# Splitting the 64-column matmuls of a convolution's first layer into two 32-column tiles

## The chip, the cores and the metric

The kernel runs on one core of one Trainium2 chip. The metric is the device time of one execution in microseconds (us), lower is better.

## What is computed

The input x has 16 images of 512 channels and 32 x 32 pixels, in float32. Two stages follow each other.

```python
# first stage: 32 small models, each on 16 of the 512 channels
perception = concat([x] + [x shifted by (r, c) for the 8 neighbours])     # 9 * 512 channels
per_g = perception.reshape(b, 32, 144, h, w)                              # 144 of them for each model
hdn = relu(einsum('bmchw,mdc->bmdhw', per_g, w1) + b1)                    # 144 -> 64
dx  = einsum('bmdhw,mcd->bmchw', hdn, w2) + b2                            # 64 -> 16
x1  = x + dx
# second stage: attention over the 1024 pixels of an image
theta, phi, g = 1x1 convolutions of x1, 512 -> 128
attn = softmax(theta @ phi)                                               # 1024 x 1024
z = batchnorm(w_w @ (attn @ g))                                           # 128 -> 512
out = z + x1
```

## The kernel before

**First stage.** The models are taken in 16 pairs; four pairs make a group, and a group with one half of the image (16 of the 32 rows, 512 pixels) makes a slot. An image has eight slots of four pairs. A slot has three kinds of TensorE work, all in plain float32, where each matmul leaves two records of LDWEIGHTS and two of MATMUL in the trace:

- `hidden_main` (L424): for each pair, two matmuls with 128 of the 144 inputs, one for each model of the pair (`which`). A model's 64 hidden units are 64 columns of the array, so the two models of a pair stand side by side: one writes partitions 0 to 63 of a PSUM bank, the other 64 to 127. The profile names the shape 128*64: 128 rows, 64 columns.
- `hidden_left` (L440): the remaining 32 inputs, eight matmuls a slot, 32 rows and 64 columns each, which add to the same banks.
- `dx` (L451): the second layer, one matmul for each pair with 128 rows (two models of 64 hidden units) and 32 columns (two models of 16 channels), four side by side in one bank.

The relu on ScalarE (L634) moves a pair's bank to `hidden` and so frees the bank for a later pair (`await_bank`: semaphore `hidden_ready`). The relu of slot s waits for `dx` of slot s - 2, which reads the same half of `hidden`. VectorE's `sum_x1` (L764) adds `dx` and x into x1, and the next `dx` waits for it (`x1_ready`), since all of them use one bank.

**Second stage.** Projections (L467 to L469), scores (L482 to L484), attention (L497 to L499) and output (L511 to L517) are matmuls of 128 rows and 128 columns on float32 values split in a high and a low part, which leave one record each. Max, exponential, normalization and transposition of the rows run on VectorE, ScalarE and GpSimd and through memory; `attend` waits for the split rows and for the split g (L816).

**Order.** Each engine's order is written out by hand. The first image's first stage runs ahead of the loop: `image_slot` runs the main products of slot s, `dx` of slot s - 1 and the left products of slot s; the loop starts when projection weights and `ww_lo` (L932) are split. Then a loop of 15 rounds runs the second stage of image n together with the first stage of image n + 1, and a last batch without a next image follows. TensorE's `batch` puts the main products of the next image in nine blocks: slot 0 after the scores of row block 5; the first pair of slot 1 after those of 6; the rest of slot 1 after `attend(n, 0)`; slot 2 after the left products of slot 1; slot 3 with the first pair of slot 4; then

```python
                    dx(n + 1, 2)
                    mains(n + 1, 4, range(1, 4))
                    mains(n + 1, 5, range(0, 1))
                    hidden_left(n + 1, 4)
```

the rest of slot 5 after `attend(n, 3)`, and at the end of the round

```python
                    dx(n + 1, 3)
                    mains(n + 1, 6, range(0, 4))
                    hidden_left(n + 1, 6)
                    dx(n + 1, 4)
                    mains(n + 1, 7, range(0, 4))
                    dx(n + 1, 5)
                    hidden_left(n + 1, 7)
                    dx(n + 1, 6)
```

Of the kernel before, what the change touches and what calls it, by code (L numbers as in the profile page):

```python
# [18 lines left out]
HIDDEN, MODEL_CH, WINDOW = 64, 16, 144  # L19
# [16 lines left out]
UNIT = 32  # L36
UNITS = CHANNELS // UNIT
# [5 lines left out]
def offset(shift):  # L43
    dr, dc = SHIFTS[shift]
    return dr * PITCH + dc


def first_unit(p, which):
    return PAIR_UNITS * p + p % 2 + (0 if which == FIRST else 4)
# [14 lines left out]
def window_of(unit):  # L64
    r = unit % UNITS
    return r // 2 if r <= INSIDE_ONE else INSIDE + CROSSING.index(unit)
# [33 lines left out]
def place_of(n, s):  # L100
    return FIRST_IMAGE[s] if isinstance(n, int) and n == 0 else s
# [9 lines left out]
def conv_attention(nc, x, w_mains, w_lefts, w2_pairs, proj_t, ww, per_channel, out):  # L111
    with ExitStack() as ctx:
        def sb(name, shape, dt=F32):
            return ctx.enter_context(nc.sbuf_tensor(name, shape, dt))
# [4 lines left out]
        windows = sb("windows", [P, WINDOWS, PADDED])  # L119
# [5 lines left out]
        w_main = sb("w_main", [P, PAIRS, 2, HIDDEN])  # L125
# [62 lines left out]
        ps = ctx.enter_context(nc.psum_tensor("ps", [P, 8, HALF], F32))  # L188
# [5 lines left out]
        def hidden_bank(s, q):  # L194
            return (GROUP_PAIRS * s + q) % HIDDEN_BANKS if s > 0 else FIRST_SLOT_BANKS[q]
# [9 lines left out]
        def shifted(image, shift_of, half):  # L205
            at = (1 + HALF_ROWS * half) * PITCH + 1 + offset(shift_of)
            return image[:, at:at + HALF_ROWS * PITCH].rearrange("p (h w) -> p h w", w=PITCH)[:, :, 0:SIDE]
# [181 lines left out]
        def _(pe):  # L389
            mm = nc.tensor.matmul  # L390

            def await_window(n, w, grp, kind, q):
                if FIRST_READ[w] == (grp, kind, q):
                    pe.wait_ge(window_loaded[w], (n + 1) * window_dmas(w) * 16)

            def await_bank(n, s, q):

                i = GROUP_PAIRS * s + q
                if i == GROUP_PAIRS or i >= 2 * HIDDEN_BANKS - 1:
                    pe.wait_ge(hidden_ready, n * SLOT_PAIRS + max(i - HIDDEN_BANKS, 0) + 1)  # L400
                elif isinstance(n, int) and n == 0:
                    return
                elif s > 0:
                    pe.wait_ge(exp_done, (n - 1) * QBLOCKS + QBLOCKS - (1 if hidden_bank(s, q) < 2 else 0))
                elif q == 0:
                    pe.wait_ge(proj_biased, (n - 1) * 6 + proj_step(0, G) + 1)
                elif q == 1:
                    pe.wait_ge(x1_ready, n * SLOTS)
                elif q == 2:
                    pe.wait_ge(tp_split, n * 4)  # L410
                else:
                    pe.wait_ge(proj_biased, n * 6)

            def hidden_main(n, s, q):
                half, grp = divmod(place_of(n, s), GROUPS)
                p = GROUP_PAIRS * grp + q
                await_bank(n, s, q)
                for which in (FIRST, SECOND):
                    unit = first_unit(p, which)
                    w = window_of(unit)  # L420
                    if half == 0:
                        await_window(n, w, grp, "main", q)
                    rows = slice(HIDDEN * which, HIDDEN * (which + 1))
                    mm(ps[rows, hidden_bank(s, q), :], w_main[:, p, which, :],  # L424
                       shifted(windows[:, w, :], unit // UNITS, half), start=True, stop=False, skip_group_check=True)

            def hidden_left(n, s):

# [91 lines left out]
            def mains(n, s, pairs):  # L520
                for q in pairs:
                    hidden_main(n, s, q)
# [83 lines left out]
            for q in range(GROUP_PAIRS):  # L606
                hidden_main(0, 0, q)
# [407 lines left out]
```

## Time and profile before

| | |
|---|---|
| median of 3 runs | 1564.57 us (1564.31 to 1564.86) |
| profiled execution | 1565.78 us, of which its span is 1564.0 us |
| TensorE matmuls busy | 1502.4 us (96%), 9348 records |
| TensorE weight loads busy | 823.0 us (53%), 9348 records |
| VectorE busy | 904.8 us (58%) |
| ScalarE busy | 757.6 us (48%) |
| GpSimd busy | 285.2 us (18%) |
| mean granted TensorE clock | 0.990 |

The span runs from the first to the last instruction of the profiled execution. PE is TensorE's matmuls and PEld its weight loads, DVE is VectorE, ACT ScalarE, POOL GpSimd. A record's length is the time from its start to its modelled end; consecutive matmuls overlap, so start to start tells more of the pace than a record's length. The timeline merges consecutive records of one line into a row (its count stands behind the x).

### The profile page before, as it was taken

The numbers are of one execution on the slowest core, as the hardware profiler recorded it, in microseconds if no ns is written. First come the engines' busy times: TensorE is split into PE (matmuls) and PEld (weight loads), VectorE is DVE, ScalarE is ACT, GpSimd is POOL, SyncE is SP. The second block draws the span as 40 slices with busy tenths as digits, with TensorE's granted clock in tenths as the row PEclk, the third lists the DMA queues.
The fourth block names the chain that finished last, engine by engine and source line by source line (L and its number), as shares of the span: only waits on it lengthen the run. The fifth ranks groups of instructions, "written<-read, shape, count | busy, mean of one in ns | idle before, by whom it ended". The sixth has DMA issues, their size and how long they took to land.

```text
span 1564.0 us, 25314 instructions
## 1 busy us (share of the span) xinstructions
PE 1502.4 (96%) x9348; PEld 823.0 (53%) x9348; DVE 904.8 (58%) x1200; ACT 757.6 (48%) x1205; POOL 285.2 (18%) x134
## 2 busy tenths in 40 slices
PE   7999999999999999999999999999999999999975
PEld 1454655446455454555546555454555546554464
DVE  1374664746547474664846557474574746647464
ACT  2554554555445454554545445554554545545541
POOL 0040310303112040210303113040220403103031
PEclk9999999999999999999999999999999999999997
DMA  8555656646466565645646466464656547456144
GB/s 230 155 198 150 236 165 187 228 144 230 141 212 213 157 219 150 226 164 186 216 141 234 149 208 232 138 231 145 213 188 188 196 143 241 160 187 233 49 152 144
DMA packets 160062, 288.43 MB, mean 184 GB/s; under 512 B 9776, under 2 KB 118320, under 8 KB 160048
## 3 DMA queue, kind: packets, MB, share of 16 engines
q1 hardware_dynamic: 160048, 288.24, 56.8%
q8 instruction: 9, 0.15, 0.0%
q14 instruction: 5, 0.04, 0.0%
HBM read 179.15 MB, written 109.05 MB: 184 GB/s over the span
## 4 chain that ended last, share of the span: by engine, by line
issue 76%; POOL 14%; PE 7%; DVE 2%; POOLq 0%; ACT 0%; DVEq 0%
POOL probs L951 14%; PE ps L424 2%; DVE x_lo L810 1%; PE ps L497 1%; PE ps L498 1%; PE ps L499 1%; DVE probs L801 1%; PE ps L440 1%; PE ps L451 1%; PE ps L467 0%; PE ps L469 0%; PE ps L468 0%; DVE x L828 0%; PE ps L511 0%; PE ps L482 0%
## 5 line engine op out<-in xcount | busy, mean ns | idle before, releaser
L951 POOL TENSOR_TENSOR probs<-probs,row_inv 128x1024 f32<-128x1024 f32 x128 | 284.5, 2233 | 1244.5 <-DVE row_inv L789 1244.5
L424 PE MATMUL ps<-windows,w_main 128*64 128x512 f32 x2048 | 481.5, 604 | 9.1 <-DMA windows<-in_x 8.2
L634 ACT ACTIVATE hidden<-ps,columns 128x512 f32<-128x512 f32 x512 | 317.5, 690 | 241.1 <-PE ps L451 128.7
L424 PEld LDWEIGHTS ps<-windows,w_main 128*64 128x64 f32 x2048 | 130.5, 136 | 306.1 <-issue 195.0
L810 DVE TENSOR_TENSOR x_lo<-x_lo,x_hi 128x1024 fp32r<-128x1024 f32 x128 | 204.6, 1625 | 13.6 <-ACT x_hi L664 13.4
L801 DVE STREAM_TRANSPOSE probs<-probs 128x1024 f32<-128x1024 f32 x128 | 156.3, 1231 | 75.4 <-PE ps L499 63.6
L764 DVE SCALAR_TENSOR_TENSOR x<-ps,columns,windows 128x512 f32<-128x512 f32 x128 | 96.0, 750 | 170.6 <-PE ps L451 151.2
L783 DVE TENSOR_REDUCE neg_max<-ps 128x1 f32<-128x1024 f32 x128 | 153.8, 1211 | 69.8 <-PE ps L484 67.6
L657 ACT ACTIVATE probs<-ps,neg_max 128x1024 f32<-128x1024 f32 x128 | 142.7, 1115 | 94.6 <-DVE neg_max L783 94.6
L497 PE MATMUL ps<-x_hi,arena 128*128 128x256 f32 x512 | 152.1, 297 | 16.8 <-DVE x_lo L810 11.2
L467 PE MATMUL ps<-x_hi,wp_hi 128*128 128x512 f32 x384 | 153.4, 399 | 0.0
L469 PE MATMUL ps<-x_hi,wp_lo 128*128 128x512 f32 x384 | 149.8, 390 | 0.0
L468 PE MATMUL ps<-x_lo,wp_hi 128*128 128x512 f32 x384 | 149.5, 389 | 0.0
L499 PE MATMUL ps<-x_lo,arena 128*128 128x256 f32 x512 | 148.3, 290 | 0.0
L828 DVE SCALAR_TENSOR_TENSOR x<-ps,shift,x 128x256 f32<-128x256 f32 x256 | 108.6, 475 | 67.8 <-PE ps L517 65.9
L498 PE MATMUL ps<-x_hi,arena 128*128 128x256 f32 x512 | 146.9, 287 | 0.0
L664 ACT CAST x_hi<-x_lo 128x1024 fp32r<-128x1024 f32 x128 | 132.7, 1050 | 24.8 <-DMA x_lo<-rows_out 24.7
L440 PE MATMUL ps<-windows,w_left 32*64 32x512 f32 x2048 | 142.6, 613 | 1.3 <-DMA windows<-in_x 1.3
L451 PE MATMUL ps<-hidden,w2s 128*32 128x512 f32 x1024 | 136.4, 605 | 0.0
L482 PE MATMUL ps<-arena 128*128 128x512 f32 x256 | 107.0, 418 | 24.4 <-ACT probs L657 24.3
L771 DVE TENSOR_TENSOR x_lo<-x,x_hi 128x512 fp32r<-128x512 f32 x128 | 87.7, 685 | 67.1 <-ACT x_hi L642 66.7
L497 PEld LDWEIGHTS ps<-x_hi,arena 128*128 128x128 f32 x512 | 99.7, 195 | 48.2 <-issue 44.4
(55 smaller groups left out, 1493.9 us busy)
## 6 DMA issues: line engine op xcount, KB each, us to landing
rows_out<-probs SPq DMA_DIRECT2D x128, 512.0 KB, 2.7
x_lo<-rows_out SPq DMA_DIRECT2D x128, 512.0 KB, 4.8
windows<-in_x SPq DMA_DIRECT2D x112, 562.0 KB, 7.2
out<-x SPq DMA_DIRECT2D x64, 512.0 KB, 3.6
windows<-in_x SPq DMA_DIRECT2D x64, 281.0 KB, 3.8
windows<-in_x SPq DMA_DIRECT2D x32, 280.8 KB, 7.0
rows_out<-g_t SPq DMA_DIRECT2D x16, 512.0 KB, 3.1
x_hi<-rows_out SPq DMA_DIRECT2D x16, 512.0 KB, 5.3
```

The lines of the kernel that those rows point to most:

```text
L424: mm(ps[rows, hidden_bank(s, q), :], w_main[:, p, which, :], shifted(windows[:, w, :], unit // UNITS, half), start=True, stop=False, skip_ ...
L440: last = mm(ps[HIDDEN * which:HIDDEN * (which + 1), hidden_bank(s, q), :], w_left[rows, grp, which, :], shifted(windows[rows, plain_of(uni ...
L451: last = mm(ps[32 * q:32 * q + 32, BANK_DX, :], w2s[:, place_of(n, s) % GROUPS * GROUP_PAIRS + q, :], hidden[:, s % 2, q, :], start=True, ...
L467: mm(bank, wp_hi[:, w, k, :], x1_hi[:, half, k, :], start=(k == 0), stop=False)
L497: mm(bank, g_hi[:, m, :], pt_hi(j)[:, m, :], start=(m == 0), stop=False)
L498: mm(bank, g_lo[:, m, :], pt_hi(j)[:, m, :], start=False, stop=False)
L499: last = mm(bank.rearrange("p (a c) -> p a c", c=BLOCK), g_hi[:, m, :], pt_lo(j, m), start=False, stop=(m == QBLOCKS - 1))
L634: activation(hidden[:, s % 2, q, :], ps[:, hidden_bank(s, q), :], ACT.Relu, bias=b1s[:, column:column + 1]).then_inc(hidden_ready, 1)
L783: nc.vector.tensor_reduce(neg_max[:, i % 2:i % 2 + 1], score_banks[i % 2], op=ALU.max, axis=AX.XY, negate=True).then_inc(max_found, 1)
L801: nc.vector.transpose(row, row).then_inc(transposed, 1)
L810: nc.vector.tensor_tensor(raw, raw.bitcast(F32), pt_hi_squares(i).bitcast(F32), ALU.subtract).then_inc(pt_split, 1)
L951: nc.gpsimd.tensor_tensor(rows, rows, row_inv[:, e].to_broadcast([P, PIXELS]), ALU.mult).then_inc(normalized, 1)
```

## The change

Each main matmul of 64 columns becomes two of 32 columns, on the two halves of the model's hidden units. Both read the same window; each has half of the weights' columns and writes 32 partitions of the bank. A pair's products are then four tiles of 128 rows and 32 columns, the shape of the second layer's (L451). Nothing else is changed.

```diff
                     w = window_of(unit)
                     if half == 0:
                         await_window(n, w, grp, "main", q)
-                    rows = slice(HIDDEN * which, HIDDEN * (which + 1))
-                    mm(ps[rows, hidden_bank(s, q), :], w_main[:, p, which, :],
-                       shifted(windows[:, w, :], unit // UNITS, half), start=True, stop=False, skip_group_check=True)
+
+                    for part in range(HIDDEN // UNIT):
+                        columns_of = slice(UNIT * part, UNIT * (part + 1))
+                        rows = slice(HIDDEN * which + UNIT * part, HIDDEN * which + UNIT * (part + 1))
+                        mm(ps[rows, hidden_bank(s, q), :], w_main[:, p, which, columns_of],
+                           shifted(windows[:, w, :], unit // UNITS, half), start=True, stop=False,
+                           skip_group_check=True)
```

(HIDDEN is 64, UNIT is 32.)

## Rows read from the trace of the kernel before

**Rows 1.** The page: busy us (share) by engine; shares of the last chain.
```profile
PE 1502.4 (96%) x9348; PEld 823.0 (53%) x9348; DVE 904.8 (58%) x1200; ACT 757.6 (48%) x1205; POOL 285.2 (18%) x134
...
issue 76%; POOL 14%; PE 7%; DVE 2%; POOLq 0%; ACT 0%; DVEq 0%
```

**Rows 2.** The page's costliest groups: busy, mean ns | idle before, what ended it.
```profile
L424 PE MATMUL ps<-windows,w_main 128*64 128x512 f32 x2048 | 481.5, 604 | 9.1 <-DMA windows<-in_x 8.2
```

**Rows 3.** Timeline of PE, one iteration's second half: start us, us, line, shape, count.
```profile
669.54 2.80 PE L424 MATMUL ps<-windows,w_main 128*64 128x512 f32 x12
672.27 0.39 PE L511 MATMUL ps<-y_hi,ww_hi 128*128 128x256 f32 x1
...
674.94 3.66 PE L424 MATMUL ps<-windows,w_main 128*64 128x512 f32 x16
678.53 0.39 PE L497 MATMUL ps<-x_hi,arena 128*128 128x256 f32 x1
...
695.75 1.06 PE L451 MATMUL ps<-hidden,w2s 128*32 128x512 f32 x8
696.74 3.65 PE L424 MATMUL ps<-windows,w_main 128*64 128x512 f32 x16
...
716.27 1.06 PE L451 MATMUL ps<-hidden,w2s 128*32 128x512 f32 x8
717.27 3.73 PE L424 MATMUL ps<-windows,w_main 128*64 128x512 f32 x16
720.93 1.06 PE L451 MATMUL ps<-hidden,w2s 128*32 128x512 f32 x8
721.93 1.11 PE L440 MATMUL ps<-windows,w_left 32*64 32x512 f32 x16
722.97 1.06 PE L451 MATMUL ps<-hidden,w2s 128*32 128x512 f32 x8
```

**Rows 4.** Timeline of PE, single passes; last, L451's records: ns min/median/max.
```profile
705.15 0.65 PE L424 MATMUL ps<-windows,w_main 128*64 128x512 f32 x2
...
678.00 0.60 PE L424 MATMUL ps<-windows,w_main 128*64 128x512 f32 x2
...
716.27 0.64 PE L451 MATMUL ps<-hidden,w2s 128*32 128x512 f32 x4
...
L451 PE MATMUL ps<-hidden,w2s x1024: 592/605/618, 26.4 to 1482.9; 128*32 128x512 f32 x171
```

**Rows 5.** Timeline of PE where a projection ends and the scores begin.
```profile
641.56 0.39 PE L469 MATMUL ps<-x_hi,wp_lo 128*128 128x512 f32 x1
641.78 0.39 PE L482 MATMUL ps<-arena 128*128 128x512 f32 x1
```

**Rows 6.** Timeline of the weight loads at the first attend.
```profile
666.47 0.19 PEld L497 LDWEIGHTS ps<-x_hi,arena 128*128 128x128 f32 x1 [0.55 <-issue]
```

**Rows 7.** Timeline of VectorE ahead of it.
```profile
665.06 1.20 DVE L816 TENSOR_TENSOR arena<-x_hi,arena 128x1024 fp32r<-128x1024 f32 x1
```

**Rows 8.** Timeline of ScalarE, relus of slot 3.
```profile
695.00 1.84 ACT L634 ACTIVATE hidden<-ps,columns 128x512 f32<-128x512 f32 x3 [0.20 <-PE ps L451]
...
697.66 0.71 ACT L634 ACTIVATE hidden<-ps,columns 128x512 f32<-128x512 f32 x1
```

**Rows 9.** Timeline of the weight loads in slot 7.
```profile
718.20 0.20 PEld L424 LDWEIGHTS ps<-windows,w_main 128*64 128x64 f32 x4 [0.74 <-ACT hidden L634]
```

**Rows 10.** Timeline of ScalarE, relus of slot 6.
```profile
717.47 2.42 ACT L634 ACTIVATE hidden<-ps,columns 128x512 f32<-128x512 f32 x4 [2.78 <-PE ps L451]
```

**Rows 11.** Timeline of VectorE ahead of the loop.
```profile
61.91 0.68 DVE L932 TENSOR_TENSOR ww_lo<-ps,ww_hi 128x512 fp32r<-128x512 f32 x1
```

**Rows 12.** The page's DMA queues, whole span: packets, MB, share of 16 engines.
```profile
q8 instruction: 9, 0.15, 0.0%
```

**Rows 13.** The DMA view from 0 to 160 us.
```profile
q8 instruction: 7, 0.11, 0.3%
```

**Rows 14.** The page's DMA issues: count, KB each, median us to landing.
```profile
rows_out<-probs SPq DMA_DIRECT2D x128, 512.0 KB, 2.7
```

## The prediction, made before the changed kernel was run

> **What bounds the kernel now.** I read the page's busy shares first: TensorE is busy for 1502.4 of 1564.0 us, and the chain that ended last is 76% "issue", time in which its engine waited for nothing that the profile shows [rows 1]. So the end is set by TensorE's own stream, and what shortens that stream shortens the kernel unless a wait takes it up again. The changed line L424 is its largest group, 2048 records of 604 ns [rows 2]; each matmul of plain float32 leaves two records, two passes over its 512 columns, and each pass loads weights anew.
>
> Next I read the timeline of TensorE over the second half of one iteration of the loop [rows 3]. From block start to block start, three pairs (12 records, six passes of two tiles side by side) take 672.27 - 669.54 = 2.73 us and four pairs (eight passes) 678.53 - 674.94 = 3.59 us. A pass is therefore (3.59 - 2.73) / 2 = 0.43 us, and a block of L424 costs 2.73 - 6 x 0.43 = 0.15 us beyond its passes. A block of the second layer (L451, four tiles side by side, two passes) takes 696.74 - 695.75 = 0.99 to 1.00 us, which is 0.86 and 0.14 beyond.
>
> That extra is what I look at closer. The first pass of an L424 block lasts 0.65 us and a later one 0.60, so 0.05 us is the first weight load, uncovered; on L451 first and later passes differ by 618 - 592 = 26 ns, half as much for half the columns [rows 4]. What is left, about 0.10 us for L424 and 0.11 for L451, lies behind the last pass, where the next block has another tile shape. Where two different lines of one shape meet, there is none of it: the last matmul of a projection starts at 641.56 and the first of the scores at 641.78, the same 0.22 to 0.23 us as within either, both 128x128 [rows 5]. I read it as the price of changing the tile shape.
>
> **The change part by part.** Each L424 matmul becomes two of 32 columns: 64 more matmuls in an iteration, so 128 more weight loads and 128 more matmul records beside 584 of each (by the code: 160 plain float32 matmuls of two passes and 264 of one). The two halves stand in different columns of the array, so a pair becomes four tiles side by side in two passes, as in L451.
>
> *Length of a pass.* Two tiles of 64 or four of 32 columns fill the same 128 columns. Four tiles of 128x32 back to back for more than two passes are not in the trace. From below: 0.43 us, since L451's second pass follows its first by 0.43 plus the 26 ns of its load. From above: the starts of tiles side by side are about (0.64 - 0.618) / 3 = 0.007 us apart [rows 4], and two more starts in each pass would make it 0.013 us longer. I take 0.43: it is the row of this very shape. The doubled number of instructions is no bound: the left blocks (L440) issue 16 records in 722.97 - 721.93 = 1.04 us, 65 ns each [rows 3], and the new main blocks need one in 107.
>
> *Blocks between other shapes.* The first load falls from 0.05 to 0.026 us, and two more starts (0.013) stand at the end of the last pass: 0.15 becomes 0.14, a gain of 0.01 to 0.015. An iteration has nine main blocks. Two (slot 0, and the first pair of slot 1) come before the first attend, whose weights come after 0.55 us of idle time at 666.47 [rows 6], just behind VectorE's split of g, which ends at 665.06 + 1.20 = 666.26 [rows 7]. That work of VectorE does not get earlier, so these two gain nothing. Four others (the rest of slot 1, slot 2, slot 3, the rest of slot 5) gain 4 x 0.015 = 0.06 us.
>
> *Blocks that now meet L451 in its own shape.* (1) dx of slot 2 at 695.75, then the rest of slot 4 at 696.74 [rows 3]: the change of shape (0.11) and the first load (0.05) go, 0.013 comes back at the end: 0.15 us. The bank releases behind it (relus of slot 3) are those of three relus that run from 695.00 to 696.84 and one that ends at 698.37 [rows 8]; the new starts of the four pairs, about 696.63, 697.49, 698.35 and 699.21, lie behind them. (2) dx of slot 4 at 716.27, then slot 7 at 717.27. Pair 0 could start at 717.15, but pair 1 waits for ScalarE: its weights load at 718.20 "<-ACT hidden" [rows 9], and the relus of slot 6, which free the bank, cannot start before that dx has ended (717.47) [rows 10]. The gain at the front is lost in this wait; the restart at 718.20 is 0.024 cheaper. (3) Slot 7, then dx of slot 5 at 720.93: 0.10 of shape and 0.026 of load go. Together (2) and (3) give 0.15 us. (4) dx of slot 3, then slot 6, has the wait of (2) and another shape behind it: 0.015 us.
>
> *The sum.* 0.06 + 0.15 + 0.15 + 0.015 = 0.375 us an iteration, 15 iterations with main blocks: 5.6 us. In the first image each of slots 1 to 7 runs main, dx, left, in the same shapes; a join of main and dx gives 0.13 to 0.15 us. Slot 7's is absorbed: the loop may start only after VectorE's ww_lo, which ends at 61.91 + 0.68 = 62.59 [rows 11]. Six joins: 0.9 us. In all 6.5 us. The profiled execution took 1565.78 us (span 1564.0 and 1.78 around it), 1.21 above the median of the runs; 1565.78 - 6.5 = 1559.3, and by the median 1564.57 - 6.5 = **1558.1 us**, 0.42% less. What a measurement here can tell from no change is about 0.2%, 3.1 us.
>
> **The rivals.**
>
> *The switch stays.* If the 0.10 us is paid whenever the kind of work changes, and not the shape, the joins give nothing but shorter first loads: seven blocks x 0.015 x 15 = 1.6 us, 1563.0, not to be told from no change. For it: no two float32 blocks of one shape meet in the trace. Against it: 641.56 to 641.78 [rows 5], two lines of one shape with no gap. Chance 0.14.
>
> *Waits take half.* The joins bring later work forward, and ScalarE or VectorE, which feed it, may be late: the dx blocks wait for x1 and hidden, attend for the split rows. I found room at each place above; a wait not seen would leave 3 us, 1561.5. Chance 0.08, on both sides of 0.2% alike.
>
> *Slower: four starts per pass.* If a pass of four waits for the last start before the next may begin, each pass after the first of a block is 0.013 us longer. Per iteration 64 - 9 = 55 such passes: 0.72 us lost, 0.375 won, 0.34 x 15 = 5.2 us slower; the first image, with 49 such passes in slots 1 to 7, loses 0.64 against its 0.9. About 5 us slower: 1569.5. It decides from 0.375 / 55 = 7 ns a pass on. Against it: L451's passes differ by its load of 26 ns and leave no room for 13 ns more; L424's are 0.05 apart with two tiles. Chance 0.10. The Trainium skill has a rule in this direction ("TensorE: Matmul & The Clock Gate", section "Measured speedup vs the span model"): a pack of tiles takes one matmul's time plus about 4 ns for each further tile. By it, as an estimate, a pass of four would be 8 ns longer than one of two, the joins' gain would be used up, and the time would be about that of before.
>
> *Slower: the longer loop no longer stays loaded.* Instruction fetches number 9 in the whole run [rows 12], 7 of them before 160 us [rows 13], so fourteen rounds of the loop pass with two at most: it stays in the chip now. TensorE's part of it grows by 256 loads and matmuls beside 2 x 584 = 1168. If it then had to be fetched again at each of 14 returns, each would cost from nothing (if queued work covers it) to the nearest transfer in the trace, 2.7 us from issue to landing [rows 14]: up to 14 x 2.7 = 38 us, 1596. Chance 0.06. The Trainium skill ("Runtime: NRT & Kernel Launch", section "Instruction fetch mechanics") gives TensorE room for 2048 instructions, by which the longer loop would still fit, and says that a branch out of the window in hand waits for a fetch; no run here shows the limit.
>
> **How the numbers follow.** My forecast has 0.62, within 1556.5 to 1560.5 by itself. Faster by more than 0.2% (below 1561.4): 0.62 + 0.04 = 0.66. Within 0.2%: 0.14 + 0.04 = 0.18. Slower: 0.10 + 0.06 = 0.16. The range takes in the forecast, half gains and the rival without a join gain: 1556.0 to 1566.0.
>
> **What would show it.** In the timeline after: L451 and L424 of slot 4 start 0.86 to 0.88 us apart where they stood 0.99 apart; dx of slot 5 follows slot 7 with no gap; a block of four pairs between other shapes takes 3.57 to 3.58 us; pair 1 of slots 6 and 7 still waits for the relu; L424 has 4096 records of about 0.6 us; the iteration falls by 0.375 us. The forecast is wrong if passes inside a main block stand more than 0.43 us apart, if the gap between L451 and L424 remains, or if an instruction fetch appears in every iteration.

## The result and the profile after

| | before | changed |
|---|---|---|
| median | 1564.56 us (6 runs, 1564.01 to 1564.91) | 1558.02 us (6 runs, 1557.24 to 1559.52) |
| ratio | | 0.9959, 95% interval 0.9946 to 0.9972 |
| profiled execution | 1565.78 us, span 1564.0 | 1557.37 us, span 1555.6 |

The forecast was 1558.1 us and faster; the measured gain is 6.5 us. The lines of the changed kernel are numbered three or four higher: main products L427, left L444, dx L455, relu L638, the first projection L471.

The page after has the same shares as before: TensorE 96% busy and 76% "issue" [rows 1]. The main products have twice the records, of nearly the same mean length as before [rows 2].

```profile
PE 1492.5 (96%) x11396; PEld 813.2 (52%) x11396; DVE 905.7 (58%) x1200; ACT 757.9 (49%) x1205; POOL 285.2 (18%) x134
...
q8 instruction: 11, 0.18, 0.1%
...
issue 76%; POOL 14%; PE 7%; DVE 2%; POOLq 0%; ACT 0%; DVEq 0%
...
L427 PE MATMUL ps<-windows,w_main 128*32 128x512 f32 x4096 | 480.0, 597 | 9.8 <-DMA windows<-in_x 8.6
```

The gain recurs in every iteration. The timeline of TensorE after, at the start of two following rounds, puts them 718.61 - 624.54 = 94.07 us apart:

```profile
624.54 0.50 PE L471 MATMUL ps<-x_hi,wp_hi 128*128 128x512 f32 x1
...
718.61 0.50 PE L471 MATMUL ps<-x_hi,wp_hi 128*128 128x512 f32 x1
```

The same first projection of the kernel before, in its timeline, 723.97 - 629.52 = 94.45 us apart, 0.38 more:

```profile
629.52 0.50 PE L467 MATMUL ps<-x_hi,wp_hi 128*128 128x512 f32 x1
...
723.97 0.50 PE L467 MATMUL ps<-x_hi,wp_hi 128*128 128x512 f32 x1
```

Over the fifteen rounds of each trace the distance is 94.03 to 94.08 after and 94.42 to 94.46 before, 0.39 on the mean. Where it comes from is seen in the timeline of TensorE of the changed kernel over the blocks of [rows 3]:

```profile
669.92 3.64 PE L427 MATMUL ps<-windows,w_main 128*32 128x512 f32 x32
673.50 0.39 PE L501 MATMUL ps<-x_hi,arena 128*128 128x256 f32 x1
...
690.72 1.06 PE L455 MATMUL ps<-hidden,w2s 128*32 128x512 f32 x8
691.60 3.62 PE L427 MATMUL ps<-windows,w_main 128*32 128x512 f32 x32
695.15 1.11 PE L444 MATMUL ps<-windows,w_left 32*64 32x512 f32 x16
...
711.06 1.06 PE L455 MATMUL ps<-hidden,w2s 128*32 128x512 f32 x8
711.94 3.84 PE L427 MATMUL ps<-windows,w_main 128*32 128x512 f32 x32
715.60 1.04 PE L455 MATMUL ps<-hidden,w2s 128*32 128x512 f32 x8
716.57 1.11 PE L444 MATMUL ps<-windows,w_left 32*64 32x512 f32 x16
```

Between other shapes a block of four pairs (slot 2) takes 673.50 - 669.92 = 3.58 us, 0.01 less than before. Where dx of slot 2 meets the main block of slot 4, the way from dx to the left block takes 695.15 - 690.72 = 4.43 us; before it was 700.33 - 695.75 = 4.58. Slot 7 is the one to look at: dx to main is now 711.94 - 711.06 = 0.88 us, 0.12 shorter, yet main to dx is 715.60 - 711.94 = 3.66, as it was (720.93 - 717.27 = 3.66 [rows 3]). The timeline of the weight loads tells why:

```profile
711.52 0.13 PEld L427 LDWEIGHTS ps<-windows,w_main 128*32 128x32 f32 x4 [0.30 <-issue]
711.95 0.13 PEld L427 LDWEIGHTS ps<-windows,w_main 128*32 128x32 f32 x4 [0.30 <-issue]
712.99 0.16 PEld L427 LDWEIGHTS ps<-windows,w_main 128*32 128x32 f32 x8 [0.92 <-ACT hidden L638]
...
714.74 0.13 PEld L427 LDWEIGHTS ps<-windows,w_main 128*32 128x32 f32 x4 [0.30 <-issue]
715.17 0.13 PEld L455 LDWEIGHTS ps<-hidden,w2s 128*32 128x32 f32 x4 [0.30 <-issue]
715.60 0.13 PEld L455 LDWEIGHTS ps<-hidden,w2s 128*32 128x32 f32 x4 [0.30 <-issue]
```

Pair 0's weights load at 711.52, under dx and well ahead of use, which a change of shape did not allow. Pair 1's come at 712.99 "<-ACT hidden", 1.93 us after dx began at 711.06, just as before (716.27 and 718.20 [rows 3, 9]): they wait for the relu, so TensorE only waits longer behind the first pair (0.92 us of idle time ahead of these loads, 0.74 before). From 714.74 on the loads follow each other every 0.43 us, from main into dx without a step.

The profiled execution is 8.4 us shorter, more than the medians' 6.5, because the first image met the half clock in another place: the first dx starts at 26.41 us before and at 24.50 after, 1.91 us apart, with no join but slot 1's ahead of it. The view of busy time by stretch has the granted clock at 0.50 (1.2 of 2.4 GHz) in the kernel before, while the main blocks of slot 1 ran:

```profile
21.03:24.44 3.41, 3.18 (x8) 1.12 (x10) 0.00 (x0) 1.82 (x4) 0.00 (x0) 0.50 1.04 225
```

In the execution of the changed kernel (same columns: stretch, length, busy us of PE, PEld, DVE, ACT and POOL, clock, DMA share, GB/s) it fell earlier, among TensorE's waits for the first windows, and slot 1 ran at 1.00:

```profile
12.70:16.10 3.40, 3.24 (x10) 0.56 (x12) 0.00 (x0) 0.00 (x0) 0.00 (x0) 0.50 1.03 405
21.07:24.50 3.43, 3.43 (x32) 1.25 (x36) 0.00 (x0) 1.59 (x3) 0.00 (x0) 1.00 1.03 229
```

### The profile page after: what moved, and what is told of

Its sections match the earlier page's. It is cut to its first block, busy times and chain, and to the rows that moved or that the text cites. A ratio compares the mean times of both kernels' runs of the same rounds, so it can differ in the third digit from the quotient of the medians.

```text
span 1555.6 us, 29410 instructions
## 1 busy us (share of the span) xinstructions
PE 1492.5 (96%) x11396; PEld 813.2 (52%) x11396; DVE 905.7 (58%) x1200; ACT 757.9 (49%) x1205; POOL 285.2 (18%) x134
## 4 chain that ended last, share of the span: by engine, by line
issue 76%; POOL 14%; PE 7%; DVE 2%; POOLq 0%; ACT 0%; DVEq 0%
POOL probs L955 14%; PE ps L427 2%; DVE x_lo L814 1%; PE ps L501 1%; PE ps L503 1%; PE ps L502 1%; DVE probs L805 1%; PE ps L444 1%; PE ps L455 1%; PE ps L471 0%; PE ps L473 0%; PE ps L472 0%; DVE x L832 0%; PE ps L515 0%; PE ps L486 0%
## 5 line engine op out<-in xcount | busy, mean ns | idle before, releaser
L427 PE MATMUL ps<-windows,w_main 128*32 128x512 f32 x4096 | 480.0, 597 | 9.8 <-DMA windows<-in_x 8.6
L638 ACT ACTIVATE hidden<-ps,columns 128x512 f32<-128x512 f32 x512 | 317.7, 690 | 235.1 <-PE ps L455 128.2
L427 PEld LDWEIGHTS ps<-windows,w_main 128*32 128x32 f32 x4096 | 118.3, 109 | 308.4 <-issue 191.2
L814 DVE TENSOR_TENSOR x_lo<-x_lo,x_hi 128x1024 fp32r<-128x1024 f32 x128 | 205.4, 1632 | 12.8 <-ACT x_hi L668 12.3
L471 PE MATMUL ps<-x_hi,wp_hi 128*128 128x512 f32 x384 | 153.1, 399 | 0.2 <-issue 0.2
L444 PE MATMUL ps<-windows,w_left 32*64 32x512 f32 x2048 | 142.6, 613 | 1.3 <-DMA windows<-in_x 1.3
L455 PE MATMUL ps<-hidden,w2s 128*32 128x512 f32 x1024 | 135.9, 602 | 0.0
```

Source lines behind the costliest of these rows:

```text
L427: mm(ps[rows, hidden_bank(s, q), :], w_main[:, p, which, columns_of], shifted(windows[:, w, :], unit // UNITS, half), start=True, stop=Fal ...
L444: last = mm(ps[HIDDEN * which:HIDDEN * (which + 1), hidden_bank(s, q), :], w_left[rows, grp, which, :], shifted(windows[rows, plain_of(uni ...
L455: last = mm(ps[32 * q:32 * q + 32, BANK_DX, :], w2s[:, place_of(n, s) % GROUPS * GROUP_PAIRS + q, :], hidden[:, s % 2, q, :], start=True, ...
L471: mm(bank, wp_hi[:, w, k, :], x1_hi[:, half, k, :], start=(k == 0), stop=False)
L638: activation(hidden[:, s % 2, q, :], ps[:, hidden_bank(s, q), :], ACT.Relu, bias=b1s[:, column:column + 1]).then_inc(hidden_ready, 1)
L814: nc.vector.tensor_tensor(raw, raw.bitcast(F32), pt_hi_squares(i).bitcast(F32), ALU.subtract).then_inc(pt_split, 1)
```

## Experiments

Two theories were tried against each other first. **Shape:** the gain is the 0.10 us, and the uncovered weight load, that fall away where two blocks of one tile shape meet. **Narrow tiles:** a main block of 32-column tiles is cheaper wherever it stands.

**1. Only the main blocks behind dx are split.**

```diff
-            def hidden_main(n, s, q):
+            def hidden_main(n, s, q, tile=HIDDEN):
...
-                    for part in range(HIDDEN // UNIT):
+                    for part in range(HIDDEN // tile):
...
-                    mains(n + 1, 4, range(1, 4))
-                    mains(n + 1, 5, range(0, 1))
+                    mains(n + 1, 4, range(1, 4), UNIT)
+                    mains(n + 1, 5, range(0, 1), UNIT)
...
-                    mains(n + 1, 6, range(0, 4))
+                    mains(n + 1, 6, range(0, 4), UNIT)
...
-                    mains(n + 1, 7, range(0, 4))
+                    mains(n + 1, 7, range(0, 4), UNIT)
```

> Only the main blocks that follow a dx block in the loop are split into 32 columns (rest of slot 4 with the first pair of slot 5, slot 6, slot 7); the other six blocks of an iteration and the whole first image keep 64. Theory (the gain is the change of tile shape that falls away where main and dx blocks meet): 0.15 + 0.15 + 0.015 = 0.315 us an iteration, 15 x 0.315 = 4.7 us, about 1559.8 us; the iteration 94.13 us; dx of slot 2 to the main block behind it 0.88 us. Rival (narrow tiles make every main block cheaper by the same amount, wherever it stands): 3 of 9 blocks of 0.39 us, 15 x 0.13 = 2.0 us, about 1562.6 us.

Measured: 1559.42 us, ratio 0.9969 (0.9958 to 0.998). In its timeline, dx and main of slot 4 stand 693.04 - 692.15 = 0.89 us apart:

```profile
692.15 1.06 PE L455 MATMUL ps<-hidden,w2s 128*32 128x512 f32 x8
693.04 3.62 PE L427 MATMUL ps<-windows,w_main 128*32 128x512 f32 x32
```

**2. All others are split, and those behind dx are not.** The same argument, given to the other seven calls of `mains` in `batch`.

> The opposite: only the six main blocks of an iteration that do not follow a dx block are split; the three behind dx blocks and the first image keep 64 columns. Theory (change of shape): six shorter first loads, of which the first two end in a wait, 4 to 6 x 0.015 x 15 = 0.9 to 1.4 us, about 1563.4 us; the gap from dx of slot 2 to main stays 0.99 to 1.00 us. Rival (every main block alike): 6 of 9 blocks, 15 x 0.26 = 3.9 us, about 1560.7 us.

Measured: 1563.98 us, ratio 1.0 (0.9991 to 1.0009). Its timeline has the gap of before, 694.62 - 693.63 = 0.99 us, between dx and the unsplit main block of slot 4:

```profile
693.63 1.06 PE L455 MATMUL ps<-hidden,w2s 128*32 128x512 f32 x8
694.62 3.65 PE L427 MATMUL ps<-windows,w_main 128*64 128x512 f32 x16
```

Three of nine blocks bring 4.9 us of the 6.5, the other six nothing that the timing can tell from zero. By the traces a round takes 94.10 us in experiment 1 and 94.39 in experiment 2, where it took 94.44 before, so the six bring 0.05 us a round. The first image, split in neither, has the rest. The narrow-tiles theory (2.0 and 3.9 us) is out on both.

**3. The other way round: dx takes 64 columns, main stays.** If the shape decides, any common shape will do.

```diff
-        w2s = sb("w2s", [P, PAIRS, 2 * MODEL_CH])
+        w2s = sb("w2s", [P, PAIRS, 4 * MODEL_CH])
...
-                for q in range(GROUP_PAIRS):
-                    last = mm(ps[32 * q:32 * q + 32, BANK_DX, :], w2s[:, place_of(n, s) % GROUPS * GROUP_PAIRS + q, :],
-                              hidden[:, s % 2, q, :], start=True, stop=True)
+                for q in (0, 2, 1, 3):
+                    last = mm(ps[64 * (q // 2):64 * (q // 2) + 64, BANK_DX, :],
+                              w2s[:, place_of(n, s) % GROUPS * GROUP_PAIRS + q, :],
+                              hidden[:, s % 2, q, :], start=(q % 2 == 0), stop=(q % 2 == 1), skip_group_check=True)
```

> The main products keep 64 columns as before; instead dx takes tiles of 64 columns: its weights get 32 columns of zeros, and two pairs add up in one tile of 64 partitions, so a dx block has four passes of two tiles where it had two passes of four. It is much slower by that: 8 blocks x 0.86 = 6.9 us an iteration and 7 in the first image, about 1670 us. What counts is the gap. Theory (one shape on both sides, no switch, whichever shape it is): from dx of slot 2 to the main block behind it 4 x 0.43 + 0.05 = 1.77 us, against 1.87 if the switch stays, and main of slot 7 to dx behind it the same as a pass inside. Rival (only tiles of 32 columns side by side join, or the price is for the change of line): 1.87 us.

Measured: 1669.33 us in its single run. The price is that of the doubled passes; the timeline of TensorE is what it was made for:

```profile
640.13 1.94 PE L451 MATMUL ps<-hidden,w2s 128*64 128x512 f32 x8
641.89 3.60 PE L424 MATMUL ps<-windows,w_main 128*64 128x512 f32 x16
...
667.64 1.89 PE L451 MATMUL ps<-hidden,w2s 128*64 128x512 f32 x8
669.46 1.11 PE L440 MATMUL ps<-windows,w_left 32*64 32x512 f32 x16
```

From dx of slot 2 to the main block behind it are 641.89 - 640.13 = 1.76 us, where 1.77 was expected without a switch and 1.87 with one; ahead of slots 6 and 7 it is 657.43 - 655.66 = 1.77 and 664.00 - 662.23 = 1.77. Where the left block stands behind dx, in another shape, the last four passes take 669.46 - 667.64 = 1.82: there the first load is covered, but the switch is paid, although the two shapes differ only in rows. So two blocks join at 64 columns as at 32. What TensorE does in the 0.10 us of a switch, no run shows.

**4. The wait that swallowed two joins.** Slots 6 and 7 gained nothing at their front. In this kernel two dx blocks move in TensorE's order, so that the relus start earlier.

```diff
                     mains(n + 1, 5, range(1, 4))
+                    dx(n + 1, 3)
                     hidden_left(n + 1, 5)
...
-                    dx(n + 1, 3)
                     mains(n + 1, 6, range(0, 4))
-                    hidden_left(n + 1, 6)
                     dx(n + 1, 4)
+                    hidden_left(n + 1, 6)
```

> The changed kernel (all main blocks split) with two dx blocks moved in TensorE's order of the loop: dx of slot 3 from behind the outputs to right behind the rest of slot 5, and dx of slot 4 from behind the left products of slot 6 to right ahead of them. Main and dx then meet three times (slot 5 with dx 3, slot 6 with dx 4, slot 7 with dx 5), and the relus that free the banks of slots 6 and 7 start earlier. Theory (the joins at the front of slots 6 and 7 were lost in the wait for the relu): slots 6 and 7 no longer pause ahead of their second pair; 28 passes in three blocks take 28 x 0.43 + 3 x 0.14 = 12.4 us where four and more pieces took 12.87 in the changed kernel, 0.4 us an iteration, 6 us more, about 1551.5 us. Rival (no wait there costs anything, or another takes its place, ScalarE being as late as before): within 1.5 us of the changed kernel's 1558.0.

Measured: 1551.32 us, ratio 0.991 (0.9896 to 0.9923), which is 6.7 us below the changed kernel; a round takes 93.62 us in its trace, 0.43 less. In its timeline slots 6 and 7 lose their pauses:

```profile
703.38 3.65 PE L427 MATMUL ps<-windows,w_main 128*32 128x512 f32 x32
706.85 1.03 PE L455 MATMUL ps<-hidden,w2s 128*32 128x512 f32 x8
...
708.86 3.64 PE L427 MATMUL ps<-windows,w_main 128*32 128x512 f32 x32
712.32 1.04 PE L455 MATMUL ps<-hidden,w2s 128*32 128x512 f32 x8
```

Main to dx takes 706.85 - 703.38 = 3.47 us in slot 6 and 712.32 - 708.86 = 3.46 in slot 7: eight passes of 0.43 and one first load. In the changed kernel slot 7 took 3.66 and could not be shorter behind dx.

**5. One join more.** dx of slot 0 also moves, from behind the second attend to behind slot 2.

```diff
                     mains(n + 1, 2, range(0, 4))
+                    dx(n + 1, 0)
                 attend(n, 1, has_next)
                 if has_next:
-                    dx(n + 1, 0)
                     hidden_left(n + 1, 2)
```

> As the reordered kernel, and dx of slot 0 also moved, from behind the second attend to right behind slot 2's main products. Theory: one more join, 0.14 us an iteration, 2.1 us, about 1549.5 us. Rival (dx of slot 0 then waits for its relus, or attend comes later and with it the outputs): no gain, 1551 to 1553.

Measured: 1552.16 us, ratio 0.9912 (0.9899 to 0.9926): no gain over the one before (a round takes 93.66 us, 0.04 more), so the rival holds. The join is there (slot 2 to dx 3.47 us), but dx had covered the way from the second attend to its output. The weight loads of that output, first of this kernel, wait for VectorE's low half of y (L521 reads it):

```profile
677.70 0.19 PEld L516 LDWEIGHTS ps<-y_hi,ww_lo 128*128 128x128 f32 x1
678.03 0.30 PEld L521 LDWEIGHTS ps<-y_lo,ww_hi 128*128 128x128 f32 x2
```

In the kernel of experiment 4 the same pair is 0.11 us apart, not 0.33:

```profile
676.11 0.19 PEld L516 LDWEIGHTS ps<-y_hi,ww_lo 128*128 128x128 f32 x1
676.22 0.31 PEld L521 LDWEIGHTS ps<-y_lo,ww_hi 128*128 128x128 f32 x2
```

VectorE is late with it, as its timeline in experiment 5 shows: a transposition stands ahead, and y_lo ends at 677.98.

```profile
676.42 1.25 DVE L805 STREAM_TRANSPOSE probs<-probs 128x1024 f32<-128x1024 f32 x1 [3.51 <-PE ps L503]
677.59 0.39 DVE L824 TENSOR_TENSOR y_lo<-ps,y_hi 128x256 fp32r<-128x256 f32 x1
```

**6. The order of experiment 5 with main products of 64 columns.**

> The order of the last kernel with the main products of 64 columns as before. Theory (the order pays through joins, and needs one shape on both sides): only the pauses in slots 6 and 7 go, 2 x 0.08 us an iteration, 15 x 0.16 = 2.4 us, about 1562.2 us. Rival (the order alone makes the gain, and the split adds its 0.4% beside it): about 1564.6 - 8.5 = 1556 us.

Measured: 1565.26 us, ratio 0.9997 (0.9989 to 1.0006). Its timeline has no pauses either (slot 7 to dx 720.76 - 717.17 = 3.59 us, 3.66 before), but the change of shape stays between them:

```profile
717.17 3.66 PE L424 MATMUL ps<-windows,w_main 128*64 128x512 f32 x16
720.76 1.07 PE L451 MATMUL ps<-hidden,w2s 128*32 128x512 f32 x8
```

The expected 2.4 us of ended pauses did not show: experiment 5's wait at the output costs what they bring, which the expectation had not counted. The timeline of the weight loads has that wait here too, 684.10 - 683.77 = 0.33 us between the two loads that stand 0.11 apart in experiment 4:

```profile
683.77 0.19 PEld L512 LDWEIGHTS ps<-y_hi,ww_lo 128*128 128x128 f32 x1
684.10 0.30 PEld L517 LDWEIGHTS ps<-y_lo,ww_hi 128*128 128x128 f32 x2
```

The whole output takes 685.24 - 683.43 = 1.81 us where it took 685.25 - 683.63 = 1.62 before, 0.2 us more, against 0.15 of ended pauses. Order alone gives nothing here; the split alone gives 6.5 us, and experiment 5, order and split together, 12.8. The order of experiment 4 without the split was not run.

**7. A longer loop.** The one rival that nothing in the trace of before could decide was the loop's length.

```diff
-            with pe.Fori(0, BATCH - 1) as n:
+            with pe.Fori(0, BATCH - 2, 2) as n:
                 batch(n, True)
+                batch(n + 1, True)
+            batch(BATCH - 2, True)
             batch(BATCH - 1, False)
```

> The changed kernel with TensorE's loop written for two images a round (7 rounds, the 15th image and the last batch behind them): the same matmuls in the same order, but about 2 x 1490 instructions in a round instead of 1490. It tries the rival that a longer loop no longer stays loaded. If there is a limit below it, instruction fetches rise from 11 in the run to some 12 a round, 80 to 90 in all. Price by the prediction's bounds: from nothing (queued work covers the return; 1558.0 us) to 2.7 us for each of 6 returns (1574 us), and more if the fetches inside a round are late too. If no limit lies below it, about 20 fetches in all and 1558.0 us.

Measured: 1581.11 us, ratio 1.0103 (1.0086 to 1.012), 23 us above the changed kernel with the same matmuls in the same order. The page of this kernel counts the fetches:

```profile
q8 instruction: 107, 1.75, 0.5%
```

And its timeline of TensorE at a return to the loop's head has a pause that waits for nothing else in the profile:

```profile
632.13 1.06 PE L455 MATMUL ps<-hidden,w2s 128*32 128x512 f32 x8
636.07 0.49 PE L471 MATMUL ps<-x_hi,wp_hi 128*128 128x512 f32 x1 [2.87 <-issue]
```

dx to the first projection takes 3.94 us where the changed kernel takes 1.00 (717.61 to 718.61): 2.9 us more. Over the six returns it is 2.5 to 3.0 us, 16.8 in all. The DMA view from 629 to 637 us has two fetches around this pause:

```profile
q8 instruction: 2, 0.03, 2.0%
```

In the changed kernel the same view has no instruction fetch from 160 to 1470 us. The rest of the 23 us lies in the projections right behind the returns, 0.3 to 1.7 us each time and 6.9 in all. Behind four returns it is a second pause, ahead of the same product each time (0.86 us of idle time at 1025.07). Behind the other two it is the granted clock. In the 3.40 us up to the end of one of these pauses (439.90 to 443.30) TensorE was busy for 0.54 us; then it worked for 3.4 us at 0.51 in the view of busy time by stretch, the lower of its two levels (1.2 and 2.4 GHz):

```profile
443.50:446.90 3.40, 3.40 (x9) 2.71 (x9) 0.00 (x0) 0.00 (x0) 0.00 (x0) 0.51 1.00 305
```

So the limit exists, between the 1490 or so instructions of a round of the changed kernel (712 weight loads, 712 matmuls and 65 others in its trace) and twice as many. "Runtime: NRT & Kernel Launch" of the Trainium skill, section "Instruction fetch mechanics", puts it at 2048 instructions for TensorE; both runs agree with that.

## Why the prediction was right, point by point

**TensorE's stream as the bound.** It held: what left the stream left the time, 0.39 us of every round, 15 x 0.39 = 5.9 us.

**The pass of four narrow tiles.** Taken at 0.43 us, and it is 0.43 (loads at 714.74, 715.17 and 715.60 above). The slower rival of four starts, which needed 7 ns a pass to decide, got none that these rows show: at 7 ns a block of four pairs would have grown by 0.05 us, and it shrank by 0.01. By the rule of a pack's span ("TensorE: Matmul & The Clock Gate" of the Trainium skill, section "Measured speedup vs the span model") a pass of four would be, as an estimate, 8 ns longer than one of two; in a run of passes the trace does not show it. The four tiles of a pass start some 7 ns apart there, and each starts 0.43 us after its own start in the pass before. At the end of a block the two further starts seem to count, as taken: an L427 block between other shapes gained 0.01 to 0.02 us and not the 0.026 of the shorter load.

**Blocks between other shapes.** They gained 0.01 to 0.02 us each, as forecast; the two ahead of the first attend ended in the wait for g, whose idle time in the timeline of the weight loads rose from 0.55 [rows 6] to 0.61 us:

```profile
661.48 0.19 PEld L501 LDWEIGHTS ps<-x_hi,arena 128*128 128x128 f32 x1 [0.61 <-issue]
```

**The joins.** Forecast 0.15 us for slot 4, 0.15 for the end of slot 7 with its restart, 0.015 for slot 6. Measured: 4.58 - 4.43 = 0.15 for slot 4; dx of slot 4 to the left block of slot 7 was 721.93 - 716.27 = 5.66 and is 716.57 - 711.06 = 5.51, again 0.15; dx of slot 3 to the left block of slot 6 was 715.23 - 710.56 = 4.67 and is 710.02 - 705.37 = 4.65. That the price belongs to the shape, which was only read from one seam of the second stage [rows 5], experiments 1 to 3 have shown. That the front of slots 6 and 7 is lost to the relu was read from one wait [rows 9, 10], and experiments 4 and 6 have shown it: with dx moved ahead, the pauses in both slots are gone.

**The first image.** Forecast 0.9 us. From the first dx to the loop's first projection the changed kernel takes 60.23 - 24.50 = 35.73 us, by its timeline:

```profile
24.50 1.07 PE L455 MATMUL ps<-hidden,w2s 128*32 128x512 f32 x8
...
60.23 0.50 PE L471 MATMUL ps<-x_hi,wp_hi 128*128 128x512 f32 x1 [0.17 <-issue]
```

In the kernel before the same way, by its timeline, is 62.89 - 26.41 = 36.48:

```profile
26.41 1.07 PE L451 MATMUL ps<-hidden,w2s 128*32 128x512 f32 x8
...
62.89 0.49 PE L467 MATMUL ps<-x_hi,wp_hi 128*128 128x512 f32 x1
```

The difference, 0.75 us, is the five joins of slots 2 to 6 at 0.15; the sixth, of slot 1, lies ahead of this stretch, where the clock differs between the two executions, and was not measured. Slot 7's join went into the wait for ww_lo, now with 0.17 us of idle time.

**What was a little off.** The round gained 0.39 and not 0.375 us. The second and the third attend became 0.01 longer each, the first projection 0.02 shorter; why was not looked into.

**Where luck was in it.** The longer loop was given 6 in 100 by rows that show only that the loop of before stays loaded. Experiment 7 shows that the rival was no fancy: a change that doubles the loop meets it. Where the limit lies between, no run shows. The rival's price, at most 2.7 us a return, came from a transfer of another queue; measured were 2.5 to 3.0 for the return itself and 3.9 on the mean with what followed. That the forecast meets the median within 0.1 us is luck too: the six runs spread over 2.3 us, and the rounds gained 0.2 us more than the 5.6 forecast.

## What to carry to other kernels

Where short blocks of TensorE work alternate, count the seams at which the tile shape changes: here each cost about 0.10 us, most of them also the uncovered first load of the block behind it, so bringing neighbours to one shape paid although no matmul became faster. Then ask what the joined block waits for: two of the joins lay behind a relu, and moving two small blocks in the order, with the split in place, won as much again. Before unrolling a loop, compare the count of instruction fetches with the number of rounds.

## What the runs showed of the hardware

Instruction fetches were the surprise: at about 1490 instructions a round TensorE's loop stayed loaded (11 fetches in a run, none of them between 160 and 1470 us), at twice that it did not (107), and each of six returns to the loop's head then stood still for 2.5 to 3.0 us although nothing else was late. Behind two of these pauses the granted clock fell to its lower level for 3.4 us, which cost about 1.6 us each time.
